# Loads of the residual pieces spread over tiles 18 to 33, each adding transfer waiting for its own piece

### What is the reference?

```python
x = x + _L0_attn_ref(_layernorm(x), Wq, Wk, Wv, Wff, bff)
x = x + _L0_xattn_ref(_layernorm(x), ctx, ctx, mask, xWq, ..., xWo, xbo)
x = x + _L0_ffn_ref(_layernorm(x), Wp, sim, temperature, W1, b1, W2, b2)

# _L0_ffn_ref
top_v, top_i = jax.lax.top_k(gate_scores, 2)
gate_probs = jax.nn.softmax(top_v, axis=-1)
comb = sum(one_hot(top_i, E) * gate_probs[..., None], axis=-2)
h = gelu(einsum('bsd,edf->ebsf', x, W1) + b1)
eo = einsum('ebsf,efd->ebsd', h, W2) + b2
out = einsum('ebsd,bse->bsd', eo, comb)
```

### Which lines change?

SP issued piece m of x3 at tile 16 + m, in tiles 16 to 24. Now pieces 0 to 6 are issued at tiles 18, 20, ..., 30 and the last two at tiles 32 and 33. Before issuing a piece SP waits until the piece before has landed. GpSimd's adding transfer for piece m and VectorE's addition of piece m wait for the count of x3_in up to piece m, where they waited for all nine.

```diff
-X3_FROM = 16
+X3_AT = tuple(18 + 2 * m for m in range(7)) + (32, 33)
...
                     if m == 0:
                         sp.wait_ge(x3_st.sem, x3_st.val(NB - 1))
+                    if m >= 1:
+                        sp.wait_ge(x3_in.sem, x3_in.val(m - 1))
                     c, rows, n = piece_of(m)
                     sp.dma_start(x3a[:, c, :], x3_d[rows].rearrange("(p c) d -> p c d", c=n)).then_inc(x3_in.sem, 16)
...
-                    if 0 <= i - X3_FROM < len(PIECES):
-                        x3_piece(i - X3_FROM)
+                    if i in X3_AT:
+                        x3_piece(X3_AT.index(i))
...
                 def add_first(m):
-                    if m == 0:
-                        pool.wait_ge(x3_in.sem, x3_in.val(len(PIECES) - 1))
+                    pool.wait_ge(x3_in.sem, x3_in.val(m))
...
-                dve.wait_ge(x3_in.sem, x3_in.val(len(PIECES) - 1))
                 for m in range(TAIL, len(PIECES)):
+                    dve.wait_ge(x3_in.sem, x3_in.val(m))
                     add_both(m)
```

### What did one profiled run look like?

The page is one execution under the profiler, slowest core; times in us unless marked ns, Lnnn a source line. Parts: engine busy times, 40 slices in busy tenths (PEclk is TensorE's granted clock), DMA queues, the critical chain, the costliest instruction groups (busy, mean ns, idle before and its releaser), DMA issues. The chain is left out here.

```text
span 1110.0 us, 30523 instructions
## 1 busy us (share of the span) xinstructions
PE 926.9 (84%) x11109; PEld 676.3 (61%) x11109; DVE 787.0 (71%) x2112; ACT 796.4 (72%) x1652; POOL 647.9 (58%) x837
## 2 busy tenths in 40 slices
PE   3575788999988998989888888878879897999991
PEld 1244556657656666666666566566557565887881
DVE  4543666777787877877887777565638875888882
ACT  2054467877787878778778767777669776999991
POOL 6213343456576676676676654556547665677875
PEclk9996789999999999999999998999889998999996
DMA  4725857756756765766667662644314465679894
GB/s 111 155 61 97 160 112 154 159 113 148 153 123 147 159 132 136 163 125 150 154 134 151 143 122 57 142 111 103 93 56 126 138 199 172 209 208 249 244 230 128
DMA packets 113757, 158.93 MB, mean 143 GB/s; under 512 B 22445, under 2 KB 87616, under 8 KB 109000
## 3 DMA queue, kind: packets, MB, share of 16 engines
q1 hardware_dynamic: 99144, 130.31, 51.0%
q0 software_dynamic: 11184, 24.02, 9.1%
q10 hardware_dynamic: 3280, 2.65, 0.8%
HBM read 103.22 MB, written 53.78 MB: 141 GB/s over the span
## 5 line engine op out<-in xcount | busy, mean ns | idle before, releaser
L979 ACT ACTIVATE probs<-sc_a 77x512 f32<-77x512 f32 (+1 forms) x512 | 301.9, 597 | 107.4 <-PE sc_a L1845 99.4
L728 POOL DMA_INDIRECT y_d<-yo,number x156 | 168.0, 1077 | 87.1 <-issue 48.7
L1244 DVE TENSOR_REDUCE negm_m<-sc_m 128x4 f32<-128x512 f32 x256 | 170.9, 683 | 56.7 <-PE sc_m L1834 49.2
L719 POOL DMA_INDIRECT xs_d<-xrow,slot_i x128 | 135.2, 1056 | 105.4 <-PE sc_a L1845 60.1
L1244 DVE TENSOR_REDUCE negm_cm<-sc_m 128x4 f32<-128x308 f32 x256 | 116.5, 471 | 79.1 <-PE sc_m L1834 65.4
L1859 PE MATMUL pv<-probs,big 128*32 128x128 f32 x4096 | 170.2, 287 | 1.4 <-issue 0.7
L1459 DVE TENSOR_TENSOR gl<-g,gh 128x512 fp32r<-128x512 f32 x156 | 107.0, 688 | 52.8 <-ACT g L1142 29.6
L1834 PE MATMUL sc_m<-qkbig 48*128 48x128 bf16 x1024 | 106.5, 235 | 32.9 <-DVE negm_m L1244 16.7
L1834 PEld LDWEIGHTS sc_m<-qkbig 48*128 48x128 bf16 x1024 | 62.6, 101 | 101.9 <-issue 51.8
L1859 PEld LDWEIGHTS pv<-probs,big 128*32 128x32 f32 x4096 | 99.7, 112 | 38.4 <-issue 9.8
L1845 PE MATMUL sc_a<-qkbig 51*128 51x128 bf16 x1024 | 103.9, 229 | 7.6 <-ACT probs L979 7.3
(11 more groups left out here) (238 smaller groups left out, 2293.1 us busy)
## 6 DMA issues: line engine op xcount, KB each, us to landing
wraw<-W_dram SPq DMA_DIRECT2D x39, 516.0 KB
xg<-xs_d SPq DMA_DIRECT2D x39, 260.0 KB
stk_q<-parts_q SPq DMA_DIRECT2D x16, 384.0 KB, 2.7
stk_k<-parts_k SPq DMA_DIRECT2D x16, 384.0 KB
qkbig<-stk_q SPq DMA_DIRECT2D x32, 192.0 KB
qkbig<-stk_k SPq DMA_DIRECT2D x32, 192.0 KB
stk_cq<-parts_cq SPq DMA_DIRECT2D x16, 384.0 KB, 2.7
cbig<-stk_cq SPq DMA_DIRECT2D x32, 192.0 KB
```

Of the source, the lines that this page charges most:

```text
L719: nc.gpsimd.indirect_dma_start(out=xs_d, in_=xrow[b % 2][:, c // 2, c % 2, :], in_offset=None, out_offset=bass.IndirectOffsetOnAxis(ap=slo ...
L728: nc.gpsimd.indirect_dma_start(out=y12_d, in_=yo[i % NY][:, c, :], in_offset=None, bounds_check=2 * B * S - 1, oob_is_err=False, out_offse ...
L979: nc.scalar.activation(probs[e % 4][0:rows], sc_a[e % 2][0:rows], ACT.Exp, scale=scale)\
L1244: nc.vector.tensor_reduce(out=negm[n][:, s, HG * g + 4 * half:HG * g + 4 * half + 4], in_=sc_m[u % 2][:, 0:4 * cols].rearrange("p (j k) -> ...
```

### How fast was the old version?

| what | us |
|---|---|
| median of 3 timed runs | 1102.9 |
| the profiled execution's own time | 1111.79 |
| its span in the profile | 1110.0 |
| TensorE (PE) busy | 926.9 (84%) |
| ScalarE (ACT) busy | 796.4 (72%) |
| VectorE (DVE) busy | 787.0 (71%) |
| GpSimd (POOL) busy | 647.9 (58%) |

### What did the forecast say?

TensorE was taken to set the pace from 950 us. From timed runs of 1102.9 us, about 1 us gained from the hole after 935 us, with the DMA backlog mostly absorbed, gave 1101.8 us, range 1096.5 to 1107.

### What happened to the run time?

New time over old: 1.0047, so close to no change.

The changed kernel takes 1105.94 us (median of 22 runs, 1096.81 to 1113.27), the kernel before 1101.54 us in its 22 runs of the same measurement (1091.12 to 1108.46). The ratio is 1.0047 with a 95% interval of 1.0024 to 1.0070: the change costs about half a per cent. Ratios with an interval leave out executions more than 1.5% above the fastest of their kernel, here the slow end of a wide scatter, so they can differ from the ratio of the two medians, which is 1.0040 here. Both kernels scatter by 16 to 17 us, which is more than the difference. Much of this scatter arises ahead of the change: in eleven profiles of all kernels here the last softmax of the attentions (ScalarE's last write of probs) starts anywhere from 808.5 to 827.9 us.

The account below looks back on a forecast made before the run.

Parts of the forecast that it names:

- waiting for each piece alone removes nothing: Before the adding transfers: last load issued 981.6 us, first adding transfer 995.6 us, so the wait for all pieces costs nothing.
- TensorE sets the pace from 950 us: Last stretch, expert tiles only: TensorE busy 15.00 of 15.00 us at full clock in windows from 950, 1010 and 1025 us.
- the DMA backlog of loads among the adds is mostly absorbed: Five pieces issued after 995 us, 9 us of DMA time; weights asked for over two tiles ahead, so mostly no delay.
- the strongest way to a slower kernel: DMA engines 0.97 to 0.99 busy from 1010 to 1040 us; half of 9 us more as late weights or rows: 1107 us.
- the hole after 935 us: Window from 935 us: 3.6 us idle TensorE plus 2.6 us clock, 6 us if queues' load caused it; about 1 us gained.
- the slower case: Whole kernel slower, chance 0.27; 1107 us if half the five late pieces' DMA time came through as late weights or rows.

### Why was the prediction right or wrong?

The main cause: the loads, moved among the adding transfers, make the first adding transfer of a piece land later. GpSimd waits for it before it issues the second one, and in that stretch an add and four scatters (the transfers that write a tile's weighted results to DRAM) take GpSimd 6.4 to 6.6 us while a tile takes 6.4, so it never makes the time good. Its idle time before adding transfers was 7.7 and 7.3 us in two profiles of the changed kernel and 2.6 and 4.8 in two of the kernel before; the last scatter started 18.75 and 14.98 us after VectorE's last result, against 12.63 and 12.67. The means differ by 3.8 us of waiting and 4.2 us of lag, and the medians of the times by 4.4 us (1105.94 and 1101.54). That it is this wait is shown by taking it away and leaving the loads where the change puts them: with second adds two or three tiles behind their first ones, GpSimd's waits were 0, the last scatter came 8.19 us after the last result, and the time was 0.9938 of the kernel before (0.9896 to 0.9979), though the DMA engines were as full. With the adds spread in the same way and the loads early, as in the kernel before, it was 0.9966 (0.9932 to 1.0001): without the waits the late loads cost nothing that can be measured. With the adds as they were, late loads measured 1.0047 and, once more, 1.0084 (1.0049 to 1.0120), and early loads with the new waits 0.9997.

Point by point:

- That waiting for each piece alone removes nothing: right. In the kernel before the last load had been issued 14 us before the first adding transfer. With the loads back at tiles 16 to 24 and the new waits kept, the ratio was 0.9997 (0.9966 to 1.0028).
- That TensorE sets the pace from 950 us: right for the tiles and not enough for the end. TensorE is busy 15.00 of 15.00 us in both windows from 1010 to 1040 us in the first profiles of both kernels, and from the result of tile 15 to that of tile 38 it took 145.7 and 143.1 us before and 143.7 and 145.1 us after. But the end is set by the last scatter, and that by GpSimd's lag. This is the step that failed: the forecast asked whether weights and rows come in time and never looked at GpSimd, whose work per tile was already at the tile's period, so that its waits for adding transfers stood in the sum at nothing; they and the lag grew by about 4 us.
- That the DMA backlog of loads among the adds is mostly absorbed: wrong at one place. Crowding was named as the strongest way to a slower kernel, at 1107 us through late weights or rows. Crowding came (a share of 1.03 and 330 GB/s from 1010 to 1025 us, against 0.99 and 266). Weights and rows mostly bore it: from 985 to 1060 us TensorE lost 0.0 and 1.0 us in the two profiles of the changed kernel, 0.7 and 0.1 in those of the kernel before, so a part of up to about 1 us through TensorE in some executions is not excluded. The transfer that didn't bear it was a first add, waited for some 6.5 us after its issue. The size was also added up a little high: the last five pieces are 2.1 MB and not 2.3, 8 us and not 9 at 260 GB/s, and four of them went out after the first add (984.0 us), the fifth 1 us ahead of it.
- That little of the hole after 935 us (3.6 us of idle TensorE and a clock of 0.77) would be in the timed runs, and that 1 us of it would be gained: not borne out. A second profile of the kernel before, of an execution of 1093.13 us, has such a hole too, one tile earlier: TensorE idle 6.3 us from 900 to 915 us, and a clock of 0.66 from 910 to 920 us. Nor does it take the loads of the pieces: in the changed kernel the first of them is issued at 930.2 us, and TensorE sat idle 5.4 us from 900 to 930 us. The clock stayed at 1.00 there in both profiles of the changed kernel, but also with the loads put back to tiles 16 to 24. From the result of tile 10 to that of tile 16 it took 55.1 and 51.6 us before, 51.3 and 51.2 us changed, and 49.9 us with the loads put back, so no gain of the change can be told from the scatter. What makes the hole stays open.
- The forecast was 1101.8 us, about 1 us faster; the measured median of 1105.94 lies in the range of 1096.5 to 1107, on the slower side, which had a chance of 0.27. That the size fits the slower case (1107 us) is luck: its mechanism, late weights or rows, was not what cost the time.

What stays open is what about the loads makes the first adds late. Loads of pieces 4 to 8 with an eighth or a quarter of their bytes brought the ratio back to that of before (0.9986 and 0.9983), which speaks for the bytes; but one of the two profiles still had 7.1 us of waits, and with all nine pieces loaded so short the waits were back to 3.3 us, as in the kernel before, and the ratio was 1.0053 (1.0021 to 1.0085). Nor did four tiles' further delay of the loads cost more (1.0032, 1.0000 to 1.0065). Waits and lag don't go strictly together either: 7.1, 7.3, 7.5 and 7.7 us of waits stood with lags of 17.2, 15.0, 16.2 and 18.8 us. How the 4.4 us of the medians divide between these waits and other things is therefore not shown. Single profiles of one kernel differ by 2 to 5 us in these waits and lags, so only sums over several, and the reordering that takes the waits to zero, carry the verdict.

### What carries over to other kernels?

Before transfers are moved, look for every engine that waits for a transfer in the middle of its own program, and compare its work per step with the period of the step: an engine with 6.4 to 6.6 us of work in a period of 6.4 passes each wait on to the end, however full TensorE is. Put the longest possible distance between a transfer and the wait for it on such an engine; here two or three tiles in place of one turned a loss of half a per cent into a gain of 0.6 (0.2 to 1.0). And a hole seen in one profiled execution is no stock to draw a gain from: a second profile shows how its place and size move, and whether it has anything to do with what is changed.

### What did the runs show of the hardware?

- Where plain transfers issued by the sync engine fall among adding transfers that GpSimd issued, some of the adding ones land later: the distance from a first add to the second, which waits for its landing, was 6.4 to 8.0 us with the loads out of the way and reached 11.2, 9.1, 9.2 and 9.6 us with loads among them. That fits the Trainium skill, page "DMA: Bandwidth & Descriptors", section "Issuing engines are not separate DMA queues", which states that transfers from different engines run on the same 16 DMA engines and interleave. Whether the loads' bytes do it is not shown.
- A DMA share of about 1.0 over 60 us did not stop TensorE for more than 0.2 us in any window of 15, with weights asked for more than two tiles ahead (the kernel with late loads and the adds apart, 985 to 1045 us). In other profiles TensorE lost up to 0.7 us in such a window: 0.74 at a share of 1.02 with the loads later still, 0.63 at 0.94 in the kernel before.
- The start of the expert stretch moves by up to 20 us between executions (the attentions' last softmax starts at 808.5 to 827.9 us). A change of 5 us behind it is read better from a distance inside the profile, such as that from the last result to the last scatter, than from one total.
